# Reordering the seam between two attentions: latent values, negated keys, the last pair's denominators and the buffer clears

**Trace summary.** How to read it: one execution, slowest core, us unless ns; L and a number is a source line. 1 busy time by engine, 2 the same in 40 slices (tenths; PEclk the granted TensorE clock), 3 DMA queues, 4 the chain that set the end, 5 groups by cost and what they waited for, 6 DMA issues and landing times.

```text
span 1604.7 us, 38783 instructions
## 1 busy us (share of the span) xinstructions
PE 1526.5 (95%) x14806; PEld 691.2 (43%) x14806; DVE 1422.7 (89%) x2198; ACT 1233.9 (77%) x1698; POOL 397.4 (25%) x563
## 2 busy tenths in 40 slices
PE   7899999999999999999899999999999999989996
PEld 4344444444444444445233333333333333466774
DVE  6888888888888888997999999999999999397888
ACT  4677776767777767664898999899989999766776
POOL 3311111221111222213135242324332432120004
PEclk9999999999999999997999999999999999999998
DMA  5311101111111011001012000200030000000001
GB/s 148 75 40 40 39 24 37 40 39 39 38 39 39 21 39 40 23 21 38 10 42 54 15 15 15 54 19 19 19 80 15 15 29 2 1 8 8 15 13 53
DMA packets 46606, 52.98 MB, mean 33 GB/s; under 512 B 9279, under 2 KB 33551, under 8 KB 46482
## 3 DMA queue, kind: packets, MB, share of 16 engines
q1 hardware_dynamic: 45584, 50.05, 10.8%
q10 hardware_dynamic: 898, 1.22, 0.3%
HBM read 15.07 MB, written 10.49 MB: 16 GB/s over the span
## 4 chain that ended last, share of the span: by engine, by line
PE 65%; DVE 20%; ACT 10%; issue 3%; POOL 1%; ACTq 0%; POOLq 0%; DVEq 0%
DVE arena L2424 17%; PE psum L592 16%; PE psum L573 12%; ACT arena L2180 7%; PE psum L1932 5%; PE psum L535 5%; PE psum L1563 5%; PE psum L1530 4%; PE psum L630 3%; PE psum L1943 3%; PE psum L609 2%; PE psum L1918 1%; PE psum L555 1%; PE psum L557 1%; PE psum L556 1%
## 5 line engine op out<-in xcount | busy, mean ns | idle before, releaser
L2424 DVE TENSOR_REDUCE arena<-psum 128x2 f32<-128x1024 f32 x490 | 565.6, 1213 | 11.2 <-PE psum L1943 9.8
L2180 ACT ACTIVATE arena<-psum 128x512 f32<-128x512 f32 x980 | 519.6, 601 | 52.0 <-PE psum L1918 46.1
L758 ACT ACTIVATE arena<-psum 128x2048 f32<-128x2048 f32 (+1 forms) x160 | 273.2, 1707 | 158.4 <-PE psum L573 158.4
L1932 PE MATMUL psum<-arena 128*32 128x256 f32 x4096 | 327.0, 391 | 1.6 <-ACT arena L2200 0.2
L592 PE MATMUL psum<-arena,hs 128*64 128x512 f32 (+3 forms) x1536 | 278.3, 497 | 0.0
L1918 PE MATMUL psum<-arena 32*128 32x512 bf16 x1024 | 255.4, 384 | 1.2 <-ACT arena L2180 0.4
L862 POOL TENSOR_SCALAR_AFFINE_SELECT arena<-arena 128x512 f32<-128x512 f32 (+1 forms) x160 | 98.5, 635 | 538.9 <-ACT arena L758 538.9
L573 PE MATMUL psum<-arena 64*128 64x512 f16 (+3 forms) x2304 | 215.9, 325 | 2.1 <-DVE arena L910 1.6
L1943 PE MATMUL psum<-arena 32*128 32x512 bf16 x980 | 189.9, 384 | 20.9 <-DVE arena L2424 13.1
L592 PEld LDWEIGHTS psum<-arena,hs 128*64 128x64 f32 x1536 | 97.1, 137 | 158.5 <-issue 150.5
L573 PEld LDWEIGHTS psum<-arena 64*128 64x128 f16 x2304 | 96.8, 94 | 134.7 <-issue 35.3
(11 more groups left out here) (223 smaller groups left out, 2029.2 us busy)
## 6 DMA issues: line engine op xcount, KB each, us to landing
arena<-arena SPq DMA_DIRECT2D x30, 512.0 KB, 2.9
arena<-arena SPq DMA_DIRECT2D x46, 128.0 KB, 2.2
arena<-latent_q SPq DMA_DIRECT2D x64, 64.0 KB, 2.0
arena<-latent_k SPq DMA_DIRECT2D x64, 64.0 KB, 2.0
arena<-arena SPq DMA_DIRECT2D x60, 64.0 KB, 2.4
X<-in_L_attn_states SPq DMA_DIRECT2D x4, 512.0 KB, 4.9
latent_q<-arena SPq DMA_DIRECT2D x16, 96.0 KB, 2.3
latent_k<-arena SPq DMA_DIRECT2D x16, 96.0 KB, 2.3
```

The lines of the kernel that those rows point to most:

```text
L758: nc.scalar.activation(probs[g], SC[:, :, 0:WIDTH[g]], ACT.Exp, scale=DH ** -0.5).then_inc(exp_done, 1)
L1932: last = nc.tensor.matmul(OT[ROWS * c:ROWS * (c + 1), h * HALF // 2:(h + 1) * HALF // 2], v_cols[par][:, kt, 2 * pr + i, :], e_probs[u % 4 ...
L2180: nc.scalar.activation(e_probs[u % 4][:, i * HALF:(i + 1) * HALF], ring(n, u, i), ACT.Exp, scale=KD ** -0.5).then_inc(e_done, 1)
L2424: nc.vector.tensor_reduce(half_tops[:, kh, qt, 2 * pr:2 * pr + 2], src.rearrange("p (i c) -> p i c", i=2), AX.X, ALU.max).then_inc(top_don ...
```

**Old kernel.**

| what | value |
|---|---|
| time, median of 3 runs | 1612.12 us (1605.72 to 1614.62) |
| profiled execution: its own time | 1606.55 us |
| profiled execution: span | 1604.7 us |
| TensorE busy, matmul | 1526.5 us (95%) |
| VectorE busy | 1422.7 us (89%) |
| ScalarE busy | 1233.9 us (77%) |
| GpSimd busy | 397.4 us (25%) |
| all four and the clock, 740 to 745 us | PE 5.00, DVE 3.99, ACT 2.05, POOL 0.00 of 5 us; granted clock 0.50 |
| the same, 775 to 780 us (main loop of the second attention) | PE 3.35, DVE 4.97, ACT 4.07, POOL 0.66 of 5 us; granted clock 1.00 |

**Task.**

```python
x = x + layernorm(attn(layernorm(x)))            # first attention
x = x + layernorm(ffn(layernorm(x)))             # latent attention, then experts

def attn(s):                                     # tanh projections, causal, 16 heads x 64
    q, k, v = (tanh(s @ W + b) for W, b in ...)
    a = softmax(where(causal, q @ k.T / 8, min))
    return tanh((a @ v) @ Wo + bo)

def ffn(hs):                                     # 16 heads x 4, all keys
    Q, K, V = hs @ q_w + q_b, hs @ k_w + k_b, hs @ v_w + v_b
    attn = softmax(Q[..., :4] @ K.T / 2)         # has a maximum per query and head
    mla = concat(attn @ V, 0) @ o_w + o_b
    ...                                          # router, top 2 of 8 experts, w1, gelu, w2
    return hs + 0.3 * moe_out
```

**Patch.** Six things are reordered, and one bank assignment is swapped.

- Latent values: VectorE adds their bias right after the sum L978, instead of four operations later; the rest and the third part of the split queries and keys also come earlier.
- Denominators: those of pair 30 are read and inverted in the place of all other pairs, and the last sums, reading and inversion of pair 31 come into pair 31's own sequence, ahead of the scaling of pair 30. TensorE computes pair 31's denominators right after its context.
- Negated keys: ScalarE copies pair 31's context and then negates the keys; both come ahead of the rounding of pair 30's context.
- Buffer clears: GpSimd clears the buffers of the maxima inside pair 31, and the value columns only after pair 31's inverses are spread.
- Quads: four are placed between the steps of both pairs' tails, instead of five; the remaining seven follow. Filler matmuls are counted anew.
- Start of the second attention: the first two wait less, turn_tops(0, 0) writes another bank and waits for less, and GpSimd splits the maxima before it normalises batch 1's input. The two banks of MAXIMA are swapped.

```diff
--- before.py
+++ after.py
@@ -597,7 +597,7 @@
             def denominators(n, par):
 
                 if at_least_int(n, N1 - 1):
-                    pe.wait_ge(acc_added, N1 - 1)
+                    pe.wait_ge(acc_added, N1 - 2)
                 elif at_least_int(n, N1 - 2):
                     pe.wait_ge(lv_ready, 2)
                 else:
@@ -615,9 +615,10 @@
 
                 if at_least_int(n, N1 - 2):
                     w_now = W_all[:, n % PAIRS, OSLOT:, :]
-                    pe.wait_ge(acc_added, N1 - 2 if n == N1 - 2 else N1 - 1)
-                    if n == N1 - 1:
+                    if n == N1 - 2:
                         pe.wait_ge(den_read, 2 * N1)
+                    else:
+                        pe.wait_ge(acc_added, N1 - 1)
                 else:
                     w_now = w_o[par]
                     pe.wait_ge(wo_in[par], 16 * (n // 2 + 1))
@@ -711,19 +712,14 @@
             each_pair(pe, pair)
             context(N1 - 1, 3, 1)
             context(N1 - 1, 4, 1)
-            pe.wait_ge(acc_added, N1 - 2)
-            keep_busy(pe, 16)
-            maxima_ahead(pe, 0, 2)
+            denominators(N1 - 1, 1)
+            maxima_ahead(pe, 0, 4)
+            pe.wait_ge(den_read, 2 * N1)
+            keep_busy(pe, 10)
+            maxima_ahead(pe, 4, 6)
+            keep_busy(pe, 10)
             output(N1 - 2, 0)
-            maxima_ahead(pe, 2, 4)
-            denominators(N1 - 1, 1)
-            maxima_ahead(pe, 4, 6)
-            pe.wait_ge(den_read, 2 * N1)
-            keep_busy(pe, 3)
-            maxima_ahead(pe, 6, 8)
-            keep_busy(pe, 3)
-            maxima_ahead(pe, 8, 10)
-            keep_busy(pe, 3)
+            maxima_ahead(pe, 6, 10)
             output(N1 - 1, 1)
 
         def first_scalar(act):
@@ -848,12 +844,12 @@
             weights_hi(act, 1, 2)
             take_biases()
             each_pair(act, pair)
-            round_ctx(N1 - 2, 0)
+            copy_out(N1 - 1, 1)
             act.wait_ge(qk_in[0], 16 * 2 * GH)
             nc.scalar.activation(k_minus, k_rows[0][:, HALF:], ACT.Copy, scale=-1.0).then_inc(minus_ready, 1)
-            differences_ahead(act, 0, 1)
-            copy_out(N1 - 1, 1)
-            differences_ahead(act, 1, 4)
+            differences_ahead(act, 0, 2)
+            round_ctx(N1 - 2, 0)
+            differences_ahead(act, 2, 4)
             round_ctx(N1 - 1, 1)
 
         def first_gpsimd(pool):
@@ -894,6 +890,9 @@
                     split_wo()
                 if at_least_int(i, AHEAD_FROM) and i % 2 == 1:
                     input_deviation(pool, (i - AHEAD_FROM) // 2)
+                if last:
+                    nc.gpsimd.memset(half_tops.rearrange("p k t j -> p (k t j)"), LOWEST).then_inc(tops_clear, 1)
+                    nc.gpsimd.memset(top_parts.rearrange("p t j r -> p (t j r)").bitcast(F32), 0.0).then_inc(tops_clear, 1)
                 mask(i, 3)
                 mask(i, 4)
                 if not at_least(i, 1):
@@ -1027,25 +1026,24 @@
                 lo_second(i, par)
                 if not last:
                     low_part(i + 1, 0, 1 - par)
+                else:
+                    first_rest()
                 hi_first(i, par)
+                if last:
+                    first_latent_values()
                 hi_second(i, par, 0)
                 if not last:
                     low_part(i + 1, 1, 1 - par)
                 else:
-                    first_rest()
+                    first_third_part()
                 hi_second(i, par, 1)
-                if at_least(i, 1) and not last:
+                if at_least(i, 1):
                     read_denominators(i - 1)
                     invert(i - 1)
                 if norm:
                     tile_moments(t)
                 if not at_least(i, 1):
                     norm_states(dve, 2)
-                if last:
-                    first_third_part()
-                    first_latent_values()
-                    read_denominators(i - 1)
-                    invert(i - 1)
                 if at_least(i, 1):
                     if not at_least(i, 2):
                         norm_states(dve, 3)
@@ -1059,13 +1057,19 @@
                     add_output(i - 2)
                 else:
                     states_lo(dve, 2 + i, PJ)
+                if last:
+                    last_sums(i, par)
                 if at_least(i, 1):
                     share(i - 1)
                     spread(i - 1)
+                if last:
+                    read_denominators(i)
+                    invert(i)
+                    scale_ctx(i - 1, 1 - par)
                 if norm:
                     norm_tile(t)
                     add_tile(t)
-                if at_least(i, 1):
+                if at_least(i, 1) and not last:
                     scale_ctx(i - 1, 1 - par)
                 if at_least_int(i, AHEAD_FROM) and i % 2 == 0:
                     input_moments(ahead, (i - AHEAD_FROM) // 2)
@@ -1096,21 +1100,17 @@
             norm_states(dve, 1)
             ahead = Steps(dve, d2)
             each_pair(dve, pair)
-            last_sums(N1 - 1, 1)
-            low_ctx(N1 - 2, 0)
             dve.wait_ge(tops_clear, 2)
             quads_ahead(dve, 0, 1)
-            add_output(N1 - 2)
-            quads_ahead(dve, 1, 2)
-            read_denominators(N1 - 1)
-            invert(N1 - 1)
-            quads_ahead(dve, 2, 3)
             share(N1 - 1)
             spread(N1 - 1)
+            low_ctx(N1 - 2, 0)
+            quads_ahead(dve, 1, 2)
             scale_ctx(N1 - 1, 1)
+            add_output(N1 - 2)
+            quads_ahead(dve, 2, 3)
+            low_ctx(N1 - 1, 1)
             quads_ahead(dve, 3, 4)
-            low_ctx(N1 - 1, 1)
-            quads_ahead(dve, 4, 5)
             add_output(N1 - 1)
 
 
@@ -1172,7 +1172,7 @@
         ao_turned, ao_ready = sem("ao_turned"), sem("ao_ready")
         proj_done, proj_added = sem("proj_done"), sem("proj_added")
 
-        MAXIMA = [bank(0, 2), bank(2, 2)]
+        MAXIMA = [bank(2, 2), bank(0, 2)]
         RING = [bank(4), bank(5), bank(6)]
         AHEAD = [bank(0, 2), bank(2, 2), bank(6, 2)]
         OT, SPARE = bank(7), bank(6)
@@ -1232,7 +1232,7 @@
 
             if h == 1:
                 return SPARE if n == N2 - 1 else ring(n, TOPS_AT[1], 2)
-            return OT if n == 0 else ring(n - 1, TOPS_AT[0], 2)
+            return RING[1] if n == 0 else ring(n - 1, TOPS_AT[0], 2)
 
         def maximum(n, m):
 
@@ -2085,7 +2085,7 @@
 
                 g, m = divmod(LEAD + u - 2, ITEMS)
                 if n == 0 and u < 2:
-                    pe.wait_ge(top_done, tops_by(0, LEAD - 1))
+                    pe.wait_ge(top_done, tops_by(0, LEAD - 3 + 2 * u))
                 else:
                     pe.wait_ge(top_done, tops_by(n + g, m))
 
@@ -2135,10 +2135,7 @@
             for m in range(14, LEAD, 2):
                 keep_busy(pe, 2)
                 maxima_ahead(pe, m, m + 2)
-            keep_busy(pe, 6)
-            pe.wait_ge(top_done, tops_by(0, LEAD - 1))
             turn_tops(0, 0)
-            keep_busy(pe, 6)
             each_group(pe, group)
             values(N2 - 1, 1, ITEMS - 2)
             values(N2 - 1, 1, ITEMS - 1)
@@ -2394,9 +2391,7 @@
                 pool.wait_ge(left_added, 1)
                 nc.gpsimd.tensor_copy(acc[:, NORMED:, :], wide(ob_b[:, :], LEFT)).then_inc(acc_set, 1)
 
-            pool.wait_ge(scores_done, 5 * N1)
-            nc.gpsimd.memset(half_tops.rearrange("p k t j -> p (k t j)"), LOWEST).then_inc(tops_clear, 1)
-            nc.gpsimd.memset(top_parts.rearrange("p t j r -> p (t j r)").bitcast(F32), 0.0).then_inc(tops_clear, 1)
+            pool.wait_ge(rden_ready, INVERSE * N1)
             for v in v_cols:
                 nc.gpsimd.memset(v.rearrange("p t j c -> p (t j c)"), 0.0).then_inc(cols_clear, 1)
             pool.wait_ge(cols_clear, 2)
@@ -2407,8 +2402,8 @@
             pool.wait_ge(ones_set, 1)
             pool.wait_ge(tops_clear, 2)
             take_values(0, 0)
+            split_tops(0, 0)
             pool_inputs(1)
-            split_tops(0, 0)
             each_group(pool, group)
             third_gpsimd(pool)
 
@@ -2544,8 +2539,9 @@
                             if j == T - 1:
                                 last.then_inc(stats2, 1)
 
-            quads_ahead(dve, 5, LEAD // 2)
+            quads_ahead(dve, 4, LEAD // 2 - 1)
             lower_queries(0, 0)
+            quads_ahead(dve, LEAD // 2 - 1, LEAD // 2)
             steps.n = 2 * T
             each_group(dve, group)
             third_vector(dve, normalise, add_projected, tops_steps)
```

**Estimate beforehand.** The prediction took a chain of waits, not an engine, to bound the kernel around the change. With the tail ending about 743 and the loop starting near 755, 10 to 11 us earlier, 1612.12 becomes 1601.0 us, range 1593.0 to 1609.0.

**Effect.** Change in run time: -0.41%.

The changed kernel takes 1603.09 us (median of 20 runs, 1599.41 to 1609.72), the kernel before 1612.20 us beside it (median of 20, 1602.97 to 1616.06). The ratio of the runs is 0.9959, with a 95% interval of 0.9945 to 0.9973: 0.41% faster, or 6.6 us of 1612.2. The profiled execution took 1599.43 us, its span is 1597.6 us (before: 1606.55 and 1604.7 us).

The account below looks back on a forecast made before the run.

Parts of the forecast that it names:

- The sign and the mechanism: Seam between the attentions: faster, by taking latent values out of the denominators' way and negating keys earlier; 1612.12 becomes 1601 us.
- the band within 0.5%: Whole kernel: time within 0.5% of the kernel before, chance 0.31.
- the one that it gave 0.64: Whole kernel: faster by over 0.5%, chance 0.64.
- The last exponential comes 4 us earlier: Pair 31: the 2.62 us TensorE idle before the denominators goes; an estimated 4 us in all up to the last exponential.
- The shares, 3.37 us for four copies, get 2 us shorter: Shares' four tiny copies: 3.37 us beside GpSimd's clears, which they no longer meet; estimated 2 us less.
- The first quad starts at 724 to 725: Start of the quads: negated keys depend only on loads and the last context, so the first quad starts 8 us earlier.
- VectorE limits the tail: Tails of pairs 30 and 31: VectorE does four quads and the same tail steps, ending about 743 instead of 753.42.
- Seven quads and the turn of the maxima take 12 us from there: Tail's end to loop: seven quads cost 14 us, less about 2 for the turn; loop starts near 755.
- The loop keeps what it is given: Loop behind the seam: it is VectorE's and keeps the 10 to 11 us by which it starts earlier.
- its strongest case against itself: Seven later quads: clock stays at 0.50, each costs about 1.8 us more, giving back 12.6 us; time ends at 1614 us.

**Why the prediction was right, and which term was mis-sized.**

The forecast was 1601 us, 11 us less than before, in a range of 1593 to 1609. Measured were 1603.09 us and, by the ratio 0.9959, 6.6 us less. The sign and the mechanism were right, the size was not: about four of the eleven microseconds did not come. That 1603.09 lies only 2 us from 1601 is in part luck, since the medians lie 9.1 us apart and the ratio gives 6.6. The measured 0.41% falls into the band within 0.5% that the forecast gave a chance of 0.31, and not into the one that it gave 0.64.

The main cause of the gain is the shorter chain of waits between the two attentions. The latent values no longer hold up pair 30's denominators, and the negated keys no longer wait for the scaled context of pair 30. Together they let the first quad (eight matmuls, an absolute value, two reductions) start 8.8 us earlier and the last output be added 11.6 us earlier (741.84 instead of 753.42). With ScalarE's old order alone put back (pair 30's context rounded ahead of the keys, pair 31's context copied behind the first difference), the last output came 7.9 us later and the kernel took 1611.15 us beside 1606.95 for the kernel before: the gain is gone. ScalarE's new order is therefore necessary; how much of it is the keys and how much the earlier copy was not tested. It is not the whole: with only the old start of the loop put back, the kernel kept about half of its gain (ratio 0.9980, 0.9959 to 1.0001).

Point by point:

- *The last exponential comes 4 us earlier.* It came at 718.17 instead of 722.20; counted from the third exponential of the same pair, 4.4 us.
- *The shares, 3.37 us for four copies, get 2 us shorter without GpSimd's clears beside them.* They took 0.76 us. The Trainium skill, "SBUF — State Buffer", section "Who interferes with whom", says that VectorE copies in a two-port mode and GpSimd contend for a shared pair of ports, and the loser is blocked for a whole instruction; the trace agrees, with 3.37 us beside the clears and 0.76 without (for pair 31's copies in the kernel before, too). In two other kernels, in which clears still ran beside them, they took 2.89 and 1.85 us.
- *The first quad starts at 724 to 725.* Its matmuls began at 724.11.
- *VectorE limits the tail (the rest of pairs 30 and 31), which ends at about 743.* It ended at 741.84. VectorE was busy for all of 730 to 735 (5.00 of 5 us) and for 4.13 of the next 5; it waited 1.49 us for the last output's matmuls. Twenty fillers (matmuls issued only to keep TensorE going) taken out of this tail put TensorE at half clock there (0.50 from 730 to 735), and the last output came only 1.0 us later.
- *Seven quads and the turn of the maxima take 12 us from there.* This step missed. They took 15.5 us (741.84 to 757.32). The forecast took the price of a quad, 2.0 us, from six quads (the turn counted in) that had run at full clock, and kept the half clock for its strongest case against itself: 0.50 through all seven quads, 1.8 us more for each. That case came in large part, at a smaller price. In the changed kernel the clock was at 0.50 from about 745 to 765, and the later quads came every 2.97 us, about 1 us more each. TensorE was busy for all of 745 to 755, with a quad's eight matmuls (1.89 us instead of 1.03) and its fillers (1.22 instead of 0.71) one behind the other, while ScalarE waited 1.95 us and VectorE 1.66 us for them: the pace was TensorE's.
- *The loop keeps what it is given.* Nearly: its first items still ran at half clock, and it took 0.9 us more. So 11.6 − 3.4 − 0.9 leaves 7.3 us, and the profiled spans differ by 7.1.

That the half clock took the missing microseconds is supported from three sides. With more fillers in the changed kernel, ahead of and between the later quads, the clock stayed at 1.00 until the quads were done; they came every 2.05 us, and the kernel took 1597.18 us beside 1606.95 (ratio 0.9926, 0.9897 to 0.9955, which overlaps a little with the changed kernel's 0.9945 to 0.9973). With twelve more fillers ahead of the first quad of the kernel before, the last output came 2.6 us earlier, but the half clock then lay under the later quads; the loop started 4.7 us later and the time rose by 0.34%. In the same way the earlier latent values and denominators of pair 30 alone brought the last output forward by 5.1 us, and the time by nothing that shows (1607.10 beside 1606.95): from there to the loop it took 19.7 us instead of 12.1. Third, the timed runs agree with it. Their mean granted clock was 0.983 in the changed kernel's 20 runs, 0.988 in 29 runs of the kernel before and 0.992 in the six with more fillers; and among the runs of one kernel the slower ones have the lower clock (the kernel before took 1600.53 us at 0.995 and 1618.42 us at 0.980).

The Trainium skill, "TensorE: Matmul & The Clock Gate", section "Terms", puts the penalty at roughly the throttled time multiplied by one minus the clock's share. From the windows of 730 to 770 us the half clock lasted 17.0 us before, 23.9 after and 6.9 with more fillers, each worked out as twice the missing clock times the length. By that page's rule that would be, as an estimate, 3.5 us lost by the change, and this trace comes near: 3.4 us went missing before the loop and 0.9 in it. For the fillers the rule gives 8.5 us, and the loop started only 2.3 us earlier, the time being 5.3 us less by the ratios; here the measurement decides. Twice as many fillers stood in TensorE's way between those quads (1.16 us of every 2.05).

What stays open: how much of the 6.6 us belongs to each part. The earlier latent values and denominators alone gave no gain clear of the noise, ScalarE's new order could not be spared, and the start of the loop was worth 3.4 us by ratios whose intervals overlap; the clears and the last sums were not moved alone. These parts don't add, because each also moves the half clock. Nor was a kernel run with no fillers between the later quads: there they stand on the very engine that sets the pace, and a quad might be cheaper without them even at half clock. Each kernel has one profile, and where the clock falls varies: in the changed kernel it was 0.83 in both windows from 735 to 745 us, and with the same tail but the old start of the loop it was 1.00 and 0.53. With more fillers the profile has the loop 2.3 us earlier and the ratios have 5.3 us; the difference is not explained.

**What to carry to other kernels.**

In this kernel a stretch of half clock cost most where TensorE's matmuls stood alone on the chain, and little where VectorE had work of its own. Before waits ahead of such a stretch are taken away, look at the granted clock in windows of a few microseconds and ask where the spell will lie afterwards. Price repeated steps from the clock that they will run at, not from that of the trace they are read in. A filler matmul paid here where it closed a gap ahead of the lone stretch, and more fillers put further ahead made the kernel slower; inside the lone stretch a filler takes the time of the engine that sets the pace.

**What the runs showed of the hardware that was not expected.**

- Work moved 5 us forward can show no gain: with the latent values and pair 30's denominators alone moved forward, the last output was added 5.1 us earlier, and the time had a ratio of 0.9991 (0.9967 to 1.0016).
- Fillers can cost more than their own time: twelve more of them, 2.7 us of TensorE time in which it would have idled, made the kernel before 0.34% slower (1.0009 to 1.0058), with the half clock moved by some 12 us.
- A half-clock spell can come far from the change. In the profile of the kernel with the latent values and pair 30's denominators alone moved, the clock was low between 1370 and 1400 us, where all other profiles but two have 1.00 throughout (those two have 0.89 and 0.93 as their mean), and from the last maximum of the loop (1362.8) to the end of the span (1615.6) it took 252.8 us instead of 243.9 in the kernel before. The windows:

```profile
1370.00:1380.00 10.00, 10.00 (x78) 4.61 (x74) 3.12 (x8) 5.67 (x7) 2.13 (x1) 0.70 0.00 0
1380.00:1390.00 10.00, 10.00 (x60) 4.70 (x52) 1.48 (x3) 4.10 (x4) 2.12 (x1) 0.50 0.01 2
1390.00:1400.00 10.00, 10.00 (x75) 4.43 (x74) 2.96 (x6) 4.56 (x5) 1.75 (x1) 0.77 0.00 0
```

Such a spell costs as much as the gain that was to be measured. It could explain much of the 10 us and more over which the runs of one kernel scatter, as the slower runs of a kernel are those with the lower mean clock; whether the change makes it rarer or more frequent was not tested.
